# First layer of a graph network: the adjacency's loads and stores issued by ScalarE instead of SyncE

### What is the reference?

```python
# x: (8192, 128) float32; adj: (8192, 8192) int32, symmetric, 0 or 1, diagonal 1, otherwise sparse
def _L0_gnn_ref(x, adj, W, attn_src, attn_dst):          # H = 4 heads, HEAD_DIM = 32
    h = (x @ W.T).reshape(n, H, HEAD_DIM)
    e_src = jnp.sum(h * attn_src, axis=-1)
    e_dst = jnp.sum(h * attn_dst, axis=-1)
    e = e_src[:, None, :] + e_dst[None, :, :]
    e = jax.nn.leaky_relu(e, negative_slope=NEG_SLOPE)
    e = jnp.where((adj == 0)[:, :, None], -jnp.inf, e)
    alpha = jax.nn.softmax(e, axis=1)
    return jnp.einsum('ijh,jhd->ihd', alpha, h).reshape(n, -1)

x = _layernorm(x + _L0_gnn_ref(x, adj, L0_gnn_W, L0_gnn_attn_src, L0_gnn_attn_dst))  # the change acts here
x = _layernorm(x + _L1_gnn_ref(x, adj))              # max over neighbours
x = _layernorm(x + _L2_gnn_ref(adj, x, L2_gnn_attn))
x = _layernorm(x + _L3_gnn_ref(x, L3_gnn_W, L3_gnn_a, adj, 8192))
```

### Which lines change?

ScalarE issues the loads of the adjacency and the stores of `maskn` and `negn` itself. Behind the first copy of a piece it issues the two stores of the piece before (`swap`) and the load of the piece that takes over that piece's slot. SyncE keeps the masks, R and the scores. The last of the loops with pieces runs its last turn written out, without further loads, and stores the last piece.

```diff
@@ -346,25 +346,11 @@
         FIRST = NPC + LEAD
         ALL = NC * NPC
 
-        def piece_at(ch, j):
-            q = FIRST + ch * NPC + j // 2
-            return q if j % 2 == 0 and q < ALL else None
-
-        def part_of(a, q):
-            return a[q // 4, :, (q % 4) * PIECE:(q % 4 + 1) * PIECE]
+        def part_of(a, t, k):
+            return a[bass.ds(t, 1), :, k * PIECE:(k + 1) * PIECE].rearrange("a p n -> p (a n)")
 
         @blk.sync
         def _(sp):
-            def load(q):
-                if q >= RING:
-                    sp.wait_ge(cast_ok, (q - RING + 1) * 2)
-                sp.dma_start(raw[:, q % RING], part_of(adj_t, q)).then_inc(raw_in[q % RING], 16)
-
-            def store(q):
-                sp.wait_ge(cast_ok, q * 2 + 2)
-                sp.dma_start(part_of(maskn, q), one[:, q % RING]).then_inc(one_st[q % RING], 16)
-                sp.dma_start(part_of(negn, q), neg[:, q % RING]).then_inc(neg_st[q % RING], 16)
-
             def step(g):
                 ch, j = divmod(g, T)
                 r = g % STEPS
@@ -383,24 +369,14 @@
                 sp.dma_start(negs[:, ch % 2], rows[0:HEADS, ch * CW:(ch + 1) * CW].partition_broadcast(P)
                              ).then_inc(negs_in[ch % 2], 16)
 
-            for q in range(RING - 1):
-                load(q)
             sp.dma_start(hd_cols[:], d0_cols).then_inc(loaded, 16)
             scores(0)
-            for q in range(FIRST):
-                load(q + RING - 1)
-                store(q)
             for g in range(STEPS - 1):
                 step(g)
             for ch in range(NC):
                 for j in range(T):
-                    q = piece_at(ch, j)
                     if ch * T + j + STEPS - 1 < NC * T:
                         step(ch * T + j + STEPS - 1)
-                    if q is not None:
-                        if q + RING - 1 < ALL:
-                            load(q + RING - 1)
-                        store(q)
                     if j == 2 * STEPS and ch + 1 < NC:
                         scores(ch + 1)
             sp.wait_ge(tally, 3 * NC)
@@ -495,32 +471,58 @@
             def cast_neg(r):
                 nc.scalar.activation(neg[:, r], raw[:, r], ACT.Copy, bias=NEG, scale=-NEG).then_inc(cast_ok, 1)
 
-            def steps(ch, i, more):
-
+            def load(t, r):
+                act.dma_start(raw[:, r], part_of(adj_t, t, r)).then_inc(raw_in[r], 16)
+
+            def store(t, r):
+                act.dma_start(part_of(maskn, t, r), one[:, r]).then_inc(one_st[r], 16)
+                act.dma_start(part_of(negn, t, r), neg[:, r]).then_inc(neg_st[r], 16)
+
+            def swap(t, r, ahead):
+
+                last_t, last_r = (t, r - 1) if r else (t - 1, RING - 1)
+                act.wait_ge(cast_ok, (t * RING + r) * 2)
+                store(last_t, last_r)
+                if ahead:
+                    load(last_t + 1, last_r)
+
+            def steps(ch, i, more, ahead=True):
+
+                t = FIRST // RING + ch * (NPC // RING) + i
                 for k in range(2 * STEPS):
                     r = k // 2
                     side_of(ch, ch * T + i * 2 * STEPS + k, k, steep[:, bass.ds(i * 2 * STEPS + k, 1)])
                     if more and k % 2 == 0:
-                        free(r, (FIRST // RING + ch * (NPC // RING) + i) * 16)
+                        free(r, t * 16)
                         cast_one(r)
+                        swap(t, r, ahead or r == 0)
                     if more and k % 2 == 1:
                         cast_neg(r)
 
             act.sem_inc(acc_copied, CT)
+            for r in range(RING):
+                load(0, r)
             for q in range(FIRST):
                 if q < RING:
                     act.wait_ge(raw_in[q], 16)
                 else:
                     free(q % RING, q // RING * 16)
                 cast_one(q % RING)
+                if q:
+                    swap(q // RING, q % RING, True)
                 cast_neg(q % RING)
             act.wait_ge(steep_ok, 1)
             for ch in range(NC):
                 rows_left = min(max(0, (ALL - FIRST - ch * NPC) // RING), T // (2 * STEPS))
                 act.wait_ge(negs_in[ch % 2], (ch // 2 + 1) * 16)
+                final = 0 < rows_left < T // (2 * STEPS)
                 if rows_left:
-                    with act.Fori(0, rows_left) as i:
+                    with act.Fori(0, rows_left - final) as i:
                         steps(ch, i, True)
+                if final:
+                    steps(ch, rows_left - 1, True, False)
+                    act.wait_ge(cast_ok, ALL * 2)
+                    store(ALL // RING - 1, RING - 1)
                 if rows_left < T // (2 * STEPS):
                     with act.Fori(rows_left, T // (2 * STEPS)) as i:
                         steps(ch, i, False)
```

### What does the profiler show before the change?

How to read it: one execution, slowest core, us unless ns; L and a number is a source line. 1 busy time by engine, 2 the same in 40 slices (tenths; PEclk the granted TensorE clock), 3 DMA queues, 4 the chain that set the end, 5 groups by cost and what they waited for, 6 DMA issues and landing times. The chain is left out here.

```text
span 11597.9 us, 312144 instructions
## 1 busy us (share of the span) xinstructions
PE 9612.6 (83%) x112903; PEld 7135.9 (62%) x112904; DVE 9626.6 (83%) x10885; ACT 5035.9 (43%) x4193; POOL 3.2 (0%) x6
## 2 busy tenths in 40 slices
PE   1588888888919999999999999965999947888884
PEld 0588888888904444444444444435999936888884
DVE  3577777778868888888888888878999969999996
ACT  3555555554201111111111111105999937888883
POOL 0000000000000000000000000000000000000000
PEclk6899999999959999999999999987999978999997
DMA  6999999998431111111111111113333327777774
GB/s 213 320 288 285 284 290 285 290 283 238 114 130 31 31 31 33 31 31 32 30 32 31 32 31 33 31 60 117 100 100 100 100 76 166 152 153 152 153 153 117
DMA packets 1983778, 1496.03 MB, mean 129 GB/s; under 512 B 1675042, under 2 KB 1808674, under 8 KB 1948452
## 3 DMA queue, kind: packets, MB, share of 16 engines
q1 hardware_dynamic: 1956644, 1467.15, 49.5%
q10 hardware_dynamic: 26752, 23.54, 0.7%
HBM read 747.97 MB, written 338.69 MB: 94 GB/s over the span
## 5 line engine op out<-in xcount | busy, mean ns | idle before, releaser
L755 PE MATMUL p_rowv<-p_hot,p_parts 128*128 x16920 | 3910.1, 382 | 96.4 <-issue 15.4
L755 PEld LDWEIGHTS p_rowv<-p_hot,p_parts 128*128 x16920 | 1654.2, 98 | 2295.8 <-issue 690.7
L831 DVE TENSOR_TENSOR p_best<-p_rowv,p_best x2050 | 2507.2, 1223 | 427.2 <-PE p_rowv L755 374.2
L435 DVE SCALAR_TENSOR_TENSOR p_s_m<-p_s_negs,p_s_d,p_s_mask 128x1024 bf16<-128x1024 f32 x1536 | 1881.1, 1280 | 746.1 <-DMA p_s_mask<-maskn 639.6
L809 ACT CAST p_order<-p_count 128x512 bf16<-128x512 f32 x1032 | 579.3, 588 | 3835.7 <-PE p_count L746 3835.7
L471 PE MATMUL p_s_acc<-p_s_rhs,p_s_m 128*128 128x66 bf16 x49152 | 2161.3, 193 | 22.1 <-issue 22.1
L1212 PE MATMUL p_acc<-p_vals,p_wT 128*128 128x128 f32 x16384 | 2048.0, 279 | 0.1
L1212 PEld LDWEIGHTS p_acc<-p_vals,p_wT 128*128 128x128 f32 x16384 | 1959.1, 196 | 1.0 <-ACT p_wT L1161 0.3
L471 PEld LDWEIGHTS p_s_acc<-p_s_rhs,p_s_m 128*128 128x128 bf16 x49152 | 1888.9, 97 | 24.0 <-issue 23.9
L822 DVE TENSOR_SCALAR p_hot<-p_order,p_turn 128x1024 bf16 x2820 | 1320.2, 480 | 246.1 <-issue 221.6
L466 PE MATMUL p_s_acc<-p_s_rhs,p_s_mask 128*128 128x132 bf16 x12288 | 1412.0, 223 | 0.9 <-issue 0.9
(11 more groups left out here) (203 smaller groups left out, 4169.0 us busy)
## 6 DMA issues: line engine op xcount, KB each, us to landing
p_s_raw<-in_adj SPq DMA_DIRECT2D x256, 1024.0 KB, 6.6
p_neg<-negn SPq DMA_DIRECT2D x512, 512.0 KB, 4.0
maskn<-p_s_one SPq DMA_DIRECT2D x256, 512.0 KB, 8.5
negn<-p_s_neg SPq DMA_DIRECT2D x256, 512.0 KB, 9.3
p_s_rhs<-rhs SPq DMA_DIRECT2D x512, 214.0 KB, 3.5
p_s_negs<-rows SPq DMA_DIRECT2D x8, 2048.0 KB, 15.7
rhs<-p_o_r SPq DMA_DIRECT2D x4, 3168.0 KB, 10.4
sums<-p_s_st ACTq DMA_DIRECT2D x8, 1584.0 KB, 16.5
```

The costliest lines, as they stand in the source:

```text
L435: nc.vector.scalar_tensor_tensor(m1[:, k % 2, hd], negs[:, ch % 2, hd], hd_cols[:, bass.ds(i * STEPS + k, 1), hd:hd + 1].rearrange("p a c ...
L755: last = nc.tensor.matmul(rowv[:, bass.ds(s % ROWS, 1), h].rearrange("p a c -> p (a c)"), parts[:, part, bass.ds(pair * 2 + side, 1)].rear ...
L831: nc.vector.tensor_tensor(cols_, rowv[:, bass.ds((s + ROWS - LAG) % ROWS, 1)].rearrange("p a h c -> p (a h c)"), cols_, ALU.max).then_inc( ...
```

### How long did it take before?

| | before |
|---|---|
| time, median of 3 (lowest to highest) | 11598.14 us (11586.62 to 11610.43) |
| profiled execution: time, span | 11599.77 us, 11597.9 us |
| TensorE busy | 9612.6 us (83%) |
| VectorE busy | 9626.6 us (83%) |
| ScalarE busy | 5035.9 us (43%) |
| queue q1 (all that SyncE issues) | 1467.15 MB, 49.5% of 16 engines' span |
| queue q10 | 23.54 MB, 0.7% |

### Did it help?

Slower: a run takes 4.6% more time than it did.

The changed kernel takes 12129.15 us (median of 4 runs, 12105.73 to 12151.42) against 11598.05 us: 1.0457 times as long, 95% interval 1.0434 to 1.0481, slower by 531 us. I had forecast 11,370 us.

A forecast was written before the change was run, and what follows sets the result against it. With three issues moved off SyncE, transfers were to bind each pair: 5.4 plus 4.2 us, 9.6 instead of 10.67. Saving 1.07 us in 220 pairs, 235 us, gave 11,370 us, 11,200 to 11,620 in 8 cases of 10.

The forecast's parts named there:

- a piece's 2.1 MB needs 5.4 us: Where first-layer sums run while the adjacency is read: one piece's transfer time per pair, at the lead's 391 GB/s.
- masks and R hold the engines at 0.46 in the quiet stretch, 4.2 us a pair: Engine time of masks and R per two TensorE steps, taken from the stretch behind the pieces, where TensorE never rests.
- together 9.6 us: Transfer time for piece, masks and R, expected to bind each of 220 pairs at 9.6 us instead of 10.67.
- The prediction's way to a loss: Engines full, alternating queues delay masks' packets, sigmoid pushed back: a quarter microsecond more per pair, 11,655 us; slower 0.13.
- ScalarE's issues pushing the sigmoid back: Part of the case for no gain or a loss: ScalarE's added issues delay its sigmoid; slower 0.13.
- those 1.4 us: SyncE's three issues per piece, from load's start to transpose's, near 1.4 us, taken out of each pair.
- SyncE's wait for a slot in the mask ring: Part of the transposes' recorded issue, up to 4.78 us against 1.16 quiet; some of the rest read as queue pushback.
- The lead: Stretch where 391 GB/s flowed at full engines: already bound by transfers, expected to stay as it was.
- ScalarE had room for the issues: In a pair ScalarE is busy about 6 us; the three issues make it 7.4 of 9.2.
- the mask is what VectorE waits for: In the stretch with pieces, VectorE's mask product waits for the transposed mask: 329.9 us in 1,800.

### Why was the prediction wrong?

**The main cause.** The large loads and stores in a queue of their own, at work beside SyncE's transposing mask loads, stall those loads; VectorE waits for the masks, and TensorE for VectorE. Moving only the queue, in the old order, took the kernel from 11606 to 12277 us (+670); keeping everything on SyncE and taking only the new order made it 11477 us (-129). The two sum to +541 beside the measured +531. With the masks loaded by plain transfers of the same bytes and packets, the kernels with and without the change took 11483 and 11479 us.

**The step that failed.** The prediction added up transfer times: "a piece's 2.1 MB needs 5.4 us; masks and R hold the engines at 0.46 in the quiet stretch, 4.2 us a pair", together 9.6 us. Those prices were taken from stretches in which each kind runs alone, and the sum assumes that they stay when both run from two queues. They didn't: the pair went from 11.0 us (mean of 600 to 2,400 us) to 13.5 us, at an unchanged DMA share of 1.06 and with 235 instead of 287 GB/s. The two terms measured 7.1 us of engine time for the piece and 7.1 for masks and R (3.6 a step instead of 2.1). Beside plain masks of the same bytes, in the same two queues, they were 6.4 and 4.0 us. The sign was wrong for this reason, and the forecast of 11,370 us with it.

The sum was too low for a single queue as well. In the kernel before the engines were marked busy at 1.07 while a pair took 11.0 us, which is 11.8 us of engine time against the 9.6 of the sum. The best kernels of this case, with only the order changed or with plain masks, stayed at 10.6 us a pair and 300 GB/s. No run came near 9.6.

**The loss was named and priced ten times too small.** The prediction's way to a loss was that two queues taking turns delay the masks' small packets, at a quarter of a microsecond a pair. The traces showed 2.44 us a pair. The delay is not an even one either: in the changed kernel five steps run at the full 4.6 us, and then two masks' issues in a row last more than 10 us each. The second half of that sentence, ScalarE's issues pushing the sigmoid back, didn't come about: VectorE's wait for the sigmoid was 19.7 us against 25.1 before, in 1,800 us.

**"The change takes those 1.4 us out of each pair."** SyncE's queue has no gap before the change, and its three issues for a piece were counted as time to be won. With only the order changed, SyncE still makes all its issues and is still without a gap in the stretch read, and the pair shrinks from 11.0 to 10.6 us on average. A mask's issue, 1.16 us in the quiet stretch, took 3.7 us in the median before and 2.8 us in the new order. The prediction put part of such a long issue down to SyncE's wait for a slot in the mask ring. The quiet stretch speaks against that: there SyncE does wait for the slot, and this shows as a gap before the issue, which itself stays at 1.16 us:

```profile
2951.65 0.58 SPq L378 DMA_DIRECT2D p_s_rhs<-rhs  x1
2955.05 1.16 SPq L376 DMA_TRANSPOSE p_s_mask<-maskn  x1
```

So we read the gapless queue as the DMA engines pushing back on the issues, not as issue work, and 1.4 us fewer of issues did not buy 1.4 us.

**What was right.** The lead stayed as it was (391 and 396 GB/s), ScalarE had room for the issues, and the mask is what VectorE waits for. The order inside the change is the gain that the prediction looked for in the queue: its 129 us came from a cause that the prediction didn't name.

**The clock fell too.** TensorE's granted clock fell from 0.98 to 0.88 in the stretch, and its busy time over the span rose by 153 us (9612.6 to 9765.9; a few matmul records are missing in the latter). That followed the waits for masks: with plain masks and the same two queues it stood at 0.96. How much of the 153 us lengthened the kernel, and how much fell into time in which TensorE would have waited for a mask anyway, was not measured.

The Trainium skill, "DMA: Bandwidth & Descriptors", section "Issuing engines are not separate DMA queues", says that transfers from different engines run on the same 16 DMA engines and interleave, so that a second issuer saves only issue time. The trace agrees that nothing was won; that the second queue cost 670 us beside transposing loads is what these runs add. The Trainium skill's section "Queues, rings and completion order", on the same page, says that each DMA engine alternates between its queues packet by packet. No run here shows the order of packets on one engine.

**Open.** Why transposing packets suffer so much more than plain ones of the same size, and why, in the new order, the loads alone in the second queue cost 208 us and the stores alone 37, but both together 652. With plain masks the engines had a little room (a share of 0.98 instead of 1.06), so part of the cure may be that their delays were absorbed. Which half of the new order, later stores or stores ahead of the load, gives its 129 us is open too. The runs give the sizes, not the mechanism.

### What carries over to other kernels?

Where a transposing DMA stream is on the critical path, try it in one queue with the bulk traffic before giving the bulk a queue of its own: here that was 652 us faster in the same order. Where bulk must move to a second queue, measure it with the transposes running, since prices of each kind alone didn't add up here. Hold such a sum against the engines' share in the kernel at hand first: 1.07 over 11.0 us a pair would have shown here that 9.6 was too low. When a change moves work and reorders it, run the reorder alone: here it was the only good part, 1.1% faster, hidden under a 5.8% loss. A gapless issuing queue beside engines at a share of 1.0 can be a sign of backpressure; look at how long the same issue lasts in a quiet stretch before counting issues as the limit.

### What did the runs show of the hardware that was not expected?

- Transposing loads of 256 KB on one queue with 2 MB of plain transfers every second step on another: engines as busy (1.06), 18% fewer bytes per second than with all in one queue (235 and 287 GB/s), single transposes landing after up to 31.4 us and issues of up to 25.4 us (29.2 and 14.4 away from a further 2 MB load in the masks' own queue). The same bytes and packets without transposing: 300 GB/s and landings of up to 23.1 us, median 7.5.
- A plain second queue was free in the lead: 396 against 391 GB/s.
- Issuing the two stores of the piece before ahead of the load, in one queue, in place of the load and then the present piece's stores, shortened the median issue of a transposing load from 3.7 to 2.8 us, and the kernel by 129 us.
- In one queue with the bulk, transposing masks in the new order took 11477 us and plain ones in the old order 11479; with the bulk in the second queue the two kinds took 12129 and 11483 us.
